# Attention and butterfly feed-forward on one core: turned maxima on VectorE, preparation in single banks, wider transfers, maxima ahead of scores

## The chip, the cores and the metric

The kernel runs on one core of one Trainium2 chip. The metric is device microseconds of one execution; a run's time is the span from the first to the last instruction plus a little around it. TensorE (PE in the profile, PEld its weight loads), VectorE (DVE), ScalarE (ACT), GpSimd (POOL) and SyncE (SP) have a queue each and meet only at semaphores.

## What is computed

```python
x = x + layernorm(attention(layernorm(x)))     # x: (4, 1024, 128), 16 heads of 8, softmax over 1024 keys
x = x + layernorm(ffn(layernorm(x)))           # 128 -> 512, butterfly (9 stages), gelu, butterfly (9), 512 -> 128

qkv = x @ W_qkv + b_qkv
energy = einsum('bqhe,bkhe->bqhk', q, k)
attn = softmax(energy, axis=-1) / sqrt(128)
out = einsum('bihv,bvhd->bihd', attn, v) @ W_out + b_out
```

## The kernel before

**Units and steps.** Attention is cut into 32 units: 4 batches, two halves of 512 queries each, four groups of 4 heads (`u = b*8 + half*4 + g`). A unit has 8 steps, one for each 128 keys, so that there are 256 steps `s`. In a step TensorE makes the transposed scores of 128 keys against 512 queries for 4 heads, in two pairs (`score_pair(s, 0)` and `(s, 1)`, two heads side by side on the upper and lower half of the rows), each into two of three PSUM banks that go round (`SCORE_BANKS`, the ring `scores`). ScalarE takes the exponential of each bank (`pr`). `weigh_v(s - 1, 0)` and `(s - 1, 1)` multiply the step before with the values, and the sums of a unit grow in PSUM bank 5; in the first step of a unit the whole width of 512 is done in part 0, otherwise each part does 256. When a unit is done, ScalarE copies bank 5 away (`copy_o`), between the second and the third exponential of the next unit's first step.

**Maxima.** The exponentials need each query's maximum. It is subtracted inside the score matmul: `qx` and `kx` have 64 rows a head; 48 hold high and low parts of q and k, two more (`SROWS`) the negated maximum in two parts against rows of ones in `kx`. So maxima are made 13 steps ahead (`LEAD`): `max_pair(c, k)` makes the same scores untransposed into pairs of banks (`MAX_BANKS`), VectorE reduces each pair (`reduce`), and after a unit's 16 reductions `chain` negates, rounds and takes the rest. TensorE turns the 32 columns (`turn_m`), ScalarE copies them (`copy_m`), and two DMAs lay them into `qx` (`load_m_rows`).

**Order on TensorE.** In each step: scores 0, maxima 0, weigh 0, scores 1, maxima 1, weigh 1. In one step of each unit `turn_m` follows, and in steps 9, 11, 13 and 15 of a batch one preparation of the next batch: turning the normed input (`xt`), projecting k, q and v. A preparation takes a pair of banks from the ring of the maxima.

**Transfers.** k and q are stored to DRAM in parts and loaded again in the row order of `kx` and `qx`; SP's queue holds them in program order: for unit u it loads unit u + 3, stores the sums of u - 1, lays the maxima of u + 1, and at u % 8 = 2 stores the next batch's k and q. Before the first step come the projections of batch 0, its stores and loads, and 13 steps of maxima alone. GpSimd norms the inputs and works through the butterfly of the feed-forward weights (`butterfly`) during the first third. A feed-forward part follows attention (from 855 us).

## Time and profile before

| | |
|---|---|
| three runs | 937.17, 934.87, 937.10 us (median 937.1) |
| the profiled execution | 939.06 us, of which 937.3 us are its span |
| mean granted TensorE clock | 0.939 of 2.4 GHz |
| TensorE / VectorE / ScalarE / GpSimd busy | 84% / 79% / 69% / 23% of the span |
| first scores | 85.43 us after the start |
| one unit without a preparation | 22.2 us |

The shares are means over a start of 85 us, 256 steps of attention and some 80 us of feed-forward; none of them says which engine sets the pace in a step. Start times of the same instruction one round apart do.

### The profile page before, as it was taken

The numbers are of one execution on the slowest core, as the hardware profiler recorded it, in microseconds if no ns is written. First come the engines' busy times: TensorE is split into PE (matmuls) and PEld (weight loads), VectorE is DVE, ScalarE is ACT, GpSimd is POOL, SyncE is SP. The second block draws the span as 40 slices with busy tenths as digits, with TensorE's granted clock in tenths as the row PEclk, the third lists the DMA queues.
The fourth block names the chain that finished last, engine by engine and source line by source line (L and its number), as shares of the span: only waits on it lengthen the run. The fifth ranks groups of instructions, "written<-read, shape, count | busy, mean of one in ns | idle before, by whom it ended". The sixth has DMA issues, their size and how long they took to land.

```text
span 937.3 us, 17293 instructions
## 1 busy us (share of the span) xinstructions
PE 790.5 (84%) x6596; PEld 319.8 (34%) x6596; DVE 739.7 (79%) x994; ACT 644.6 (69%) x1216; POOL 214.5 (23%) x232
## 2 busy tenths in 40 slices
PE   4154987988999889999999889989989999899995
PEld 2021323333333333333333323333333333345874
DVE  5884867899888768888888678888888888736763
ACT  2001855777888757888887578788788888876774
POOL 5221999997000300000000000000000000012664
PEclk9555988999999989999999889999999999999998
DMA  4223112533111002211110013011100000001101
GB/s 137 105 87 120 61 46 83 174 127 104 42 39 39 16 16 83 84 33 41 41 41 16 13 29 135 13 46 44 43 30 16 16 17 16 20 26 34 49 22 46
DMA packets 26836, 50.38 MB, mean 54 GB/s; under 512 B 3331, under 2 KB 13828, under 8 KB 25734
## 3 DMA queue, kind: packets, MB, share of 16 engines
q1 hardware_dynamic: 22934, 38.66, 13.2%
q0 software_dynamic: 2592, 9.44, 3.0%
q10 hardware_dynamic: 1232, 1.20, 0.4%
q8 instruction: 53, 0.87, 0.4%
q14 instruction: 25, 0.20, 0.1%
HBM read 31.73 MB, written 17.04 MB: 52 GB/s over the span
## 4 chain that ended last, share of the span: by engine, by line
PE 73%; ACT 8%; DVE 6%; issue 6%; DMA 5%; SPq 1%; POOL 1%; ACTq 0%; POOLq 0%; DVEq 0%
PE ps L1033 27%; PE ps L1015 25%; PE ps L1003 11%; ACT pr L633 7%; DVE mx L764 3%; PE ps L1166 2%; PE ps L1160 2%; DMA q_parts<-qkp 1%; PE ps L1056 1%; DMA qx<-q_parts 1%; DMA qx<-mrow 1%; SPq L313 1%; DMA k_parts<-qkp 1%; DVE qkp L797 1%; PE ps L1102 1%
## 5 line engine op out<-in xcount | busy, mean ns | idle before, releaser
L764 DVE TENSOR_REDUCE mx<-ps 128x2 f32<-128x1024 f32 x512 | 625.3, 1225 | 128.8 <-PE ps L1003 122.5
L633 ACT ACTIVATE pr<-ps 128x512 f32<-128x512 f32 x1024 | 556.0, 595 | 133.4 <-PE ps L1015 133.4
L1015 PE MATMUL ps<-qx,kx 64*128 64x512 f32 x1024 | 260.8, 495 | 78.3 <-ACT pr L633 67.7
L1033 PE MATMUL ps<-pr,vst 128*9 128x256 f32 (+1 forms) x3840 | 319.0, 405 | 0.0
L1003 PE MATMUL ps<-kx,qx 62*128 62x512 f32 x1024 | 230.4, 426 | 44.1 <-DMA kx<-k_parts 21.1
L1015 PEld LDWEIGHTS ps<-qx,kx 64*128 64x128 f32 x1024 | 109.6, 186 | 312.8 <-ACT pr L633 259.4
L1003 PEld LDWEIGHTS ps<-kx,qx 62*128 62x128 f32 x1024 | 114.5, 198 | 60.3 <-DVE mx L764 21.5
L516 POOL TENSOR_TENSOR ve<-mv,eps_c 128x8 f32<-128x8 f32 (+1 forms) x17 | 3.5, 204 | 531.5 <-DVE mv L873 525.4
L1033 PEld LDWEIGHTS ps<-pr,vst 128*9 128x9 f32 x3840 | 57.2, 88 | 173.1 <-issue 106.7
L619 ACT COPY osb<-ps 128x512 f32<-128x512 f32 x32 | 18.7, 585 | 38.1 <-PE ps L1033 38.1
L599 ACT COPY mrow<-ps 32x128 f32<-32x128 f32 x32 | 8.1, 254 | 51.4 <-PE ps L1042 51.3
L437 POOL TENSOR_SCALAR xn<-x_all,mv,rstd 128x128 f32<-128x128 f32 x24 | 18.7, 787 | 79.1 <-PE ps L966 79.1
L1166 PE MATMUL ps<-wdn,wst 128*128 128x128 f32 x256 | 32.6, 278 | 0.8 <-ACT wst L653 0.8
L1166 PEld LDWEIGHTS ps<-wdn,wst 128*128 128x128 f32 x256 | 30.1, 192 | 2.4 <-ACT wst L653 2.0
L1160 PE MATMUL ps<-x1t,up_y 128*128 128x512 f32 (+1 forms) x80 | 30.3, 516 | 0.0
L472 POOL TENSOR_TENSOR bf_t<-dn_y,wst 128x512 f32<-128x512 f32 x18 | 26.7, 1484 | 4.7 <-DMA wst<-L_ffn_down_weights 3.8
L653 ACT ACTIVATE wst<-ps,bup 128x512 f32<-128x512 f32 (+1 forms) x40 | 22.0, 598 | 6.1 <-PE ps L1160 6.0
L472 POOL TENSOR_TENSOR bf_t<-up_y,wst 128x512 f32<-128x512 f32 x16 | 24.1, 1508 | 0.8
L472 POOL TENSOR_TENSOR bf_t<-row_y,wst 1x512 f32<-1x512 f32 x16 | 23.8, 1487 | 1.3
L524 POOL TENSOR_TENSOR rs<-ve,neghalf 128x8 f32<-128x8 f32 (+1 forms) x17 | 22.9, 1348 | 1.8 <-POOL nm L519 0.8
L1160 PEld LDWEIGHTS ps<-x1t,up_y 128*128 128x128 f32 x80 | 14.2, 190 | 9.9 <-issue 9.5
L700 DVE MEMSET kx<- 32x2048 f32 (+1 forms) x4 | 13.9, 3472 | 4.4 <-issue 3.1
(101 smaller groups left out, 376.0 us busy)
## 6 DMA issues: line engine op xcount, KB each, us to landing
kx<-k_parts SPq DMA_DIRECT2D x32, 256.0 KB
qx<-q_parts SPq DMA_DIRECT2D x62, 128.0 KB, 3.1
q_parts<-qkp SPq DMA_DIRECT2D x28, 256.0 KB
wst<-L_ffn_up_weights POOLq DMA_DIRECT2D x9, 512.0 KB, 4.3
wst<-L_ffn_down_weights POOLq DMA_DIRECT2D x9, 512.0 KB, 4.7
k_parts<-qkp SPq DMA_DIRECT2D x6, 512.0 KB
o_sums<-osb SPq DMA_DIRECT2D x128, 18.0 KB
o_in<-o_sums SPq DMA_DIRECT2D x16, 144.0 KB
```

Source lines behind the costliest of these rows:

```text
L437: last = nc.gpsimd.tensor_scalar(xn[:, t, :], x_all[:, b * KT + t, :], mv[:, b, t, 0:1], rstd[:, b, t:t + 1], ALU.subtract, ALU.mult)
L472: then(nc.gpsimd.tensor_tensor(bf_t[0:rows, r, :].rearrange("p (n o j) -> p n o j", o=2, j=stride), y[:, :, r:r + 1, :].to_broadcast(shape ...
L524: nc.gpsimd.tensor_tensor(rs3[:, norms, :], ve3[:, norms, :], neghalf[:, 0:rows * BT].rearrange("p (r t) -> p r t", t=BT), ALU.pow).then_i ...
L619: nc.scalar.copy(osb[:, u % 2, :], ps[:, 5, :]).then_inc(o_bank_free, 1)
L633: nc.scalar.activation(pr[:, 2 * (s % 2) + n // 2, n % 2, :], ps[:, SCORE_BANKS[scores.place("s", s, n)], :], ACT.Exp).then_inc(exp_done, 1)
L653: nc.scalar.activation(gt[:, c, start:start + n], ps[:, bank, start:start + n], ACT.Gelu, bias=bup[:, c:c + 1]).then_inc(gelu_done, 1)
L764: nc.vector.tensor_reduce(mx[:, c // STEPS % 2, :, c % STEPS, k], ps[:, MAX_BANKS[maxima.place("max", c, k)], :], AX.X, ALU.max).then_inc( ...
L1003: nc.tensor.matmul(banks[:, side, :], side_rows(qx, SROWS, side)[:, g, j, t * P:(t + 1) * P], side_rows(kx, SROWS, side)[:, g, j, k * 512: ...
L1015: nc.tensor.matmul(ps[:, SCORE_BANKS[scores.place("s", s, 2 * j + side)], :], side_rows(kx, ROWS, side)[:, g, j, kt * P:(kt + 1) * P], sid ...
L1033: last = nc.tensor.matmul(ps[32 * h:32 * h + VW, 5, t], vst[:, b % 2, kt, g, h, :], pr[:, 2 * (s % 2) + h // 2, h % 2, t], start=(kt == 0) ...
L1160: nc.tensor.matmul(ps[:, bank, start:start + n], up_y[:, 0, c * P:(c + 1) * P], x1t[:, start:start + n], start=True, stop=True).then_inc(h ...
L1166: last = nc.tensor.matmul(ps[:, 5, tt * P:(tt + 1) * P], gt[:, c, tt * P:(tt + 1) * P], wdn[:, c, :], start=(c == 0), stop=(c == HC - 1))
```

## The change

- **The maxima are turned by VectorE.** `chain` negates into a tile of 128 x 32 and a VectorE transpose turns it in blocks; GpSimd makes the two parts (`split_m`); two DMAs store them to DRAM (`m_dram`) and, when these have landed, two more lay them into `qx`. `turn_m` and `copy_m` go.
- **Preparation in single score banks.** A batch's preparation is cut into eight pieces of 512 columns, each in one bank of the ring of the scores, at steps 10 to 26 of the batch before. ScalarE reads a piece, and GpSimd splits k and q or adds the bias of v (`split_piece`). Five pieces of batch 1 are made among the first 13 steps of maxima, three in the first steps. The stores follow at u % 8 = 4.
- **Transfers.** The columns of the projections are ordered anew, so that the outermost dimension of the stores of k and q counts 16 and not 2 or 8; q is stored three times and not four; a load is cut into four of 16 rows each. The first batch is stored whole.
- **Start.** The ones of `kx` for groups 1 to 3 are copied by ScalarE and not set by VectorE; ScalarE does it ahead of the copy for which TensorE waits before the first maxima. The first maxima rows are laid from ScalarE's queue during the 13 steps.
- **Order.** In each step: maxima 0, scores 0, weigh 0, maxima 1, scores 1, weigh 1. GpSimd's butterfly is spread, five operations a unit.

```diff
+PIECES_OF_BATCH = (("xt", 0), ("xt", 1), ("k", 0), ("k", 1), ("v", 0), ("v", 1), ("q", 0), ("q", 1))
+PIECE_STEPS = (10, 12, 14, 17, 19, 21, 23, 26)
+FIRST_PIECE_STEPS = (3, 5, 7, 9, 11, LEAD + 1, LEAD + 3, LEAD + 5)
...
-            def store_k(b, g0, g1, done):
+            def store_k(b):
                 for i in range(PARTS):
-                    sp.wait_ge(part1_ready if i == 0 else part2_ready, parts_of(b, 0))
-                    sp.dma_start(k_dram[b, g0:g1, :, i].rearrange("g s e j t -> (g s) (e j) t"),
-                                 qkp[g0 * 32:g1 * 32, 1, i, :].bitcast(FP32)).then_inc(done, 16)
-
-            def store_q(b, half, g0, g1, done):
-                for i in range(PARTS):
-                    sp.wait_ge(part1_ready if i == 0 else part2_ready, parts_of(b, 1 + half))
-                    for rep in range(PARTS):
...
+                for n in range(PARTS + 1):
+                    if b == 0:
+                        sp.wait_ge(part2_ready if n == 1 else part1_ready, parts_of(1 + half))
+                    elif n == 0:
+                        sp.wait_ge(piece_split, splits_before(piece_of("q", b, half) + 1))
+                    sp.dma_start(q_dram[b, half, :, :, n].rearrange("g s e j t -> (e j) (g s) t"),
+                                 qkp[:, 0, n % 2, half * QH:(half + 1) * QH].bitcast(FP32)
+                                 ).then_inc(q_stored[half], 16)
...
-                    sp.dma_start(side_rows(kx, PROD, side)[:, g].rearrange("r j t -> r (j t)").bitcast(FP32),
-                                 k_dram[b, g:g + 1, side].rearrange("o i e j t -> o (i e) (j t)")
-                                 .to_broadcast([PARTS, PARTS * D, 2 * N])).then_inc(k_loaded[g], 16)
+                    for rep in range(PARTS):
+                        r0 = side * HALF + rep * PARTS * D
+                        sp.dma_start(kx[r0:r0 + PARTS * D, g].rearrange("r j t -> r (j t)").bitcast(FP32),
+                                     k_dram[b, g, side].rearrange("i e j t -> (i e) (j t)")).then_inc(k_loaded[g], 16)
 
             def load_q(b, half, g):
...
-                sp.wait_ge(m_copied, u + 1)
+                sp.wait_ge(m_part2, u + 1)
+                for i in range(PARTS):
+                    sp.dma_start(m_dram[u, i].rearrange("c a r -> a c r"), mparts[:, u % 2, i, :].bitcast(FP32)
+                                 ).then_inc(m_stored, 16)
+                sp.wait_ge(m_stored, MLOAD * (u + 1))
                 for side in range(2):
-                    sp.dma_start(qx[side * HALF + SROWS:side * HALF + ROWS, u % NG]
-                                 .rearrange("i j t -> i (j t)").bitcast(FP32),
-                                 mrow[side * MCOLS // 2:(side + 1) * MCOLS // 2, :]).then_inc(m_loaded[u % 2], 16)
+                    sp.dma_start(m_rows(u, side), m_of_side(u, side)).then_inc(m_loaded[u % 2], 16)
 
...
-                if u % (2 * NG) == 2 and b < B:
-                    store_k(b, 0, NG, k_stored)
-                    store_q(b, 0, 0, NG, q_stored[0])
-                    store_q(b, 1, 0, NG, q_stored[1])
+                if u % (2 * NG) == 4 and b < B:
+                    store_k(b)
+                    store_q(b, 0)
+                    store_q(b, 1)
...
+            def split_piece(n):
+                (kind, half), b = PIECES_OF_BATCH[n % NPIECES], n // NPIECES + 1
+                if kind == "xt":
+                    return
+                pool.wait_ge(piece_read, n + 1)
...
+                                        ).then_inc(piece_split, 1)
+
+            def split_m(u):
+                pool.wait_ge(mchain, CH * (u + 1))
+                if u > 1:
+                    pool.wait_ge(m_stored, MLOAD * (u - 1))
+                nc.gpsimd.tensor_copy(mparts[:, u % 2, 0, :], mt[:, :]).then_inc(m_part1, 1)
+                pool.wait_ge(m_part1, u + 1)
+                nc.gpsimd.tensor_tensor(mparts[:, u % 2, 1, :], mt[:, :], mparts[:, u % 2, 0, :].bitcast(FP32),
+                                        ALU.subtract).then_inc(m_part2, 1)
...
+                if c % STEPS == 0 and c > 0:
+                    split_m(c // STEPS - 1)
+                if piece_at(c) is not None:
+                    split_piece(piece_at(c))
...
+            act.wait_ge(ones_ready, 2)
             for side in range(2):
-                act.dma_start(side_rows(qx, PROD, side)[:, 0].rearrange("r j t -> r (j t)").bitcast(FP32),
-                              q_dram[0, 0, 0, side].rearrange("i r e j t -> (i r e) (j t)")).then_inc(q_loaded[0], 16)
+                rows = slice(side * HALF + PROD, side * HALF + ROWS)
+                nc.scalar.copy(kx[rows, 1:NG, :, :].rearrange("p g j t -> p g (j t)"),
+                               kx[rows, 0:1, :, :].rearrange("p g j t -> p g (j t)").bitcast(FP32)
+                               .to_broadcast([ROWS - PROD, NG - 1, 2 * N])).then_inc(ones_copied, 1)
             act.wait_ge(setup_mm, 2)
...
+            def read_piece(n):
+                (kind, half), b = PIECES_OF_BATCH[n % NPIECES], n // NPIECES + 1
+                bank = ps[:, SCORE_BANKS[scores.place("piece", n)], :]
+                act.wait_ge(piece_mm, n + 1)
...
-                                         ).then_inc(part1_ready, 1)
+                    nc.scalar.copy(xt[:, half * QH:(half + 1) * QH], bank).then_inc(piece_read, 1)
+                    return
+                if (n - 2) % NPIECES not in (0, 1) and n >= 2:
+                    act.wait_ge(piece_split, splits_before(n - 1))
+                if kind == "v":
+                    nc.scalar.copy(fresh[:, n % 2, :], bank).then_inc(piece_read, 1)
+                else:
...
+                    act.wait_ge(m_part2, 1)
+                    for i in range(PARTS):
+                        act.dma_start(m_dram[0, i].rearrange("c a r -> a c r"), mparts[:, 0, i, :].bitcast(FP32)
+                                      ).then_inc(m_stored, 16)
+                    act.wait_ge(m_stored, MLOAD)
+                    for side in range(2):
+                        act.dma_start(m_rows(0, side), m_of_side(0, side)).then_inc(m_loaded[0], 16)
             act.wait_ge(o_bank_free, 1)
...
+            def make_piece(n):
+                (kind, half), b = PIECES_OF_BATCH[n % NPIECES], n // NPIECES + 1
+                before = scores.before("piece", n)
+                place_read(before)
+                bank = SCORE_BANKS[scores.place("piece", n)]
...
                 if kind == "v":
-                    for t in range(KT):
-                        last = project_v(t, numbers[t // 4], t % 4)
-                    last.then_inc(v_mm, 1)
+                    for t in range(4):
+                        last = project_v(4 * half + t, bank, t)
+                    last.then_inc(piece_mm, 1)
+                else:
+                    nc.tensor.matmul(ps[:, bank, :], wqk[:, "qk".index(kind), :], xt[:, half * QH:(half + 1) * QH],
+                                     start=True, stop=True).then_inc(piece_mm, 1)
...
             for c in range(LEAD):
                 max_pair(c, 0)
                 max_pair(c, 1)
-            turn_m(0)
+                if piece_at(c) is not None:
+                    make_piece(piece_at(c))
             for s in range(TOTAL):
-                score_pair(s, 0)
                 if s + LEAD < TOTAL:
...
+                score_pair(s, 0)
                 if s > 0:
                     weigh_v(s - 1, 0)
-                score_pair(s, 1)
                 if s + LEAD < TOTAL:
                     max_pair(s + LEAD, 1)
+                score_pair(s, 1)
                 if s > 0:
                     weigh_v(s - 1, 1)
                 if s == TOTAL - 1:
                     project_out(2)
                     transpose_x1(0)
-                if unit_of_m(s) is not None:
-                    turn_m(unit_of_m(s))
-                if prepared(s) is not None:
-                    prepare(*prepared(s))
+                if piece_at(s + LEAD) is not None:
+                    make_piece(piece_at(s + LEAD))
                 beside_attention(s - (TOTAL - 11))
...
+                    if u == 0:
+                        dve.wait_ge(zeros_ready, 5)
+                    nc.vector.tensor_reduce(negm[:, 0:HG * QT].rearrange("p (s c) -> p s c", s=2), mx[:, u % 2, :, :, :],
+                                            AX.X, ALU.max, negate=True).then_inc(mchain, 1)
+                    dve.wait_ge(mchain, u * CH + 1)
+                        dve.wait_ge(m_part2, u)
+                    nc.vector.transpose(mt[:, :], negm[:, :]).then_inc(mchain, 1)
+
+            for c in range(TOTAL + 1):
+                for k in range(2):
+                    if c < TOTAL:
+                        reduce(c, k)
+                    if c % STEPS == 0 and c > 0:
+                        chain(c // STEPS - 1, k)
```

## Rows read from the trace of the kernel before

**Rows 1.** The page: the chain that ended last, by engine.
```profile
PE 73%; ACT 8%; DVE 6%; issue 6%; DMA 5%; SPq 1%; POOL 1%; ACTq 0%; POOLq 0%; DVEq 0%
```

**Rows 2.** Timeline of an ordinary step: start, duration, instruction, idle before and releaser.
```profile
257.50 0.50 PE L1015 MATMUL ps<-qx,kx 64*128 64x512 f32 x2
...
258.01 1.09 ACT L633 ACTIVATE pr<-ps 128x512 f32<-128x512 f32 x2 [0.16 <-PE ps L1015]
...
258.75 0.50 PE L1015 MATMUL ps<-qx,kx 64*128 64x512 f32 x2
```

**Rows 3.** Timeline of a step near the end, where no maxima are left to make.
```profile
850.40 0.50 PE L1015 MATMUL ps<-qx,kx 64*128 64x512 f32 x2 [0.23 <-ACT pr L633]
...
851.65 0.50 PE L1015 MATMUL ps<-qx,kx 64*128 64x512 f32 x2 [0.20 <-ACT pr L633]
...
852.08 0.12 PEld L1033 LDWEIGHTS ps<-pr,vst 128*9 128x9 f32 x8 [0.24 <-ACT pr L633]
```

**Rows 4.** Timeline where ScalarE copies a unit's sums: with maxima, without.
```profile
264.99 0.50 PE L1015 MATMUL ps<-qx,kx 64*128 64x512 f32 x2
...
267.57 0.49 PE L1015 MATMUL ps<-qx,kx 64*128 64x512 f32 x2 [1.30 <-ACT pr L633]
...
832.20 0.50 PE L1015 MATMUL ps<-qx,kx 64*128 64x512 f32 x2 [0.22 <-ACT pr L633]
...
834.54 0.50 PE L1015 MATMUL ps<-qx,kx 64*128 64x512 f32 x2 [0.21 <-ACT pr L633]
```

**Rows 5.** Timeline of TensorE around a turn of the maxima.
```profile
254.52 0.50 PE L1015 MATMUL ps<-qx,kx 64*128 64x512 f32 x2
...
255.74 0.28 PE L1042 MATMUL ps<-ident,mparts 128*32 128x128 f32 x1
256.25 0.50 PE L1015 MATMUL ps<-qx,kx 64*128 64x512 f32 x2 [0.23 <-ACT pr L633]
```

**Rows 6.** The chain: the wide weighing of units 1, 11, 12, 19.
```profile
113.19 0.98 PE ps L1033 x8
...
372.40 0.97 PE ps L1033 x8
...
394.61 0.97 PE ps L1033 x8
...
566.96 0.97 PE ps L1033 x8
```

**Rows 7.** The chain: a preparation's turning and its projection of k.
```profile
314.31 1.04 PE ps L966 x8
...
320.80 1.91 PE ps L1056 x4
```

**Rows 8.** Timeline of the start, PE, ACT's queue and DVE.
```profile
18.68 2.58 ACTq L586 DMA_DIRECT2D q_parts<-qkp  x4
...
31.36 1.59 ACTq L590 DMA_DIRECT2D qx<-q_parts  x2
...
41.95 1.22 PE L1003 MATMUL ps<-kx,qx 62*128 62x512 f32 x4 [21.10 <-DMA kx<-k_parts]
...
43.28 18.17 DVE L764 TENSOR_REDUCE mx<-ps 128x2 f32<-128x1024 f32 x16
...
63.62 1.22 PE L1003 MATMUL ps<-kx,qx 62*128 62x512 f32 x4 [3.58 <-DMA qx<-q_parts]
...
85.43 0.80 PE L1015 MATMUL ps<-qx,kx 64*128 64x512 f32 x2 [10.38 <-DMA qx<-mrow]
```

**Rows 9.** Groups by line: ScalarE's copy of 1024 columns.
```profile
L605 ACT COPY xt<-ps 128x1024 f32<-128x1024 f32 x3 | 3.0, 1013 | 0.5 <-PE ps L966 0.5
```

**Rows 10.** Windows: us, busy PE, PEld, DVE, ACT, POOL; clock, DMA share, GB/s.
```profile
8.00:14.00 6.00, 4.03 (x14) 3.06 (x15) 2.32 (x10) 1.17 (x2) 1.70 (x2) 1.00 1.16 309
...
269.00:274.00 5.00, 4.45 (x44) 1.71 (x40) 4.50 (x5) 3.94 (x9) 0.00 (x0) 1.00 0.13 52
42.00:63.00 21.00, 12.30 (x32) 4.47 (x32) 19.42 (x28) 0.00 (x0) 8.99 (x11) 0.50 0.24 79
```

**Rows 11.** DMA issues: KB each, median us from issue to landing.
```profile
out<-x_all SPq DMA_DIRECT2D x8, 256.0 KB, 2.3
```

More of the change, by code:

```diff
@@ L90, in pair, with piece @@
             maxima.add(("max", c, k), "max", 2 * c + k + 1)
+    def piece(c):
+        if piece_at(c) is not None:
+            scores.add(("piece", piece_at(c)), "piece", piece_at(c) + 1)
     for c in range(LEAD):
         pair(c)
-    scores.add(("m", 0), "m", 1)
+        piece(c)
     for s in range(TOTAL):
@@ L99, in count_rings @@
             pair(s + LEAD)
-        u, what = unit_of_m(s), prepared(s)
-        if u is not None:
-            scores.add(("m", u), "m", u + 1)
-        if what is not None:
-            counts[by[what[0]]] += 1
-            maxima.add(what, by[what[0]], counts[by[what[0]]])
+        piece(s + LEAD)
     return scores, maxima
@@ L455, in _, with butterfly_op @@
             batch_xn(1)
-            steps = [0]
-            def then(ins):
-                ins.then_inc(bf_step, 1)
-                steps[0] += 1
-                pool.wait_ge(bf_step, steps[0])
-            def butterfly(y_in, y_out, w, stride, rows, transposed):
+            nc.gpsimd.memset(negm[:, :], 0.0).then_inc(zeros_ready, 1)
+            def butterfly_op(n, part, y_in, y_out, w, stride, rows, transposed, done):
                 nb = HID // (2 * stride)
@@ new lines, in _ @@
+            for c in range(TOTAL + 1):
[3 more added lines that the diff above has]
+                    split_piece(piece_at(c))
+                if c == LEAD + 2:
+                    pool.wait_ge(exp_scores, 1)
+                    load_stage(0)
+                    load_stage(1)
+                    pool.wait_ge(w_ffn_loaded, 16 * N_FFN_W)
+                    pool.wait_ge(setup_copied, 2)
+                if c > 2 * STEPS and 2 <= c % STEPS < 7 and bf_done < BF_STEPS - 2:
+                    butterfly_step(bf_done)
+                    bf_done += 1
+                for b in range(2, B):
+                    if c == (b - 1) * BATCH - 3 * STEPS + 7:
+                        batch_xn(b)
@@ L810, in _ @@
-            for c in range(LEAD):
-                max_step(c, 0)
-                max_step(c, 1)
-            for s in range(TOTAL):
-                if s + LEAD <= TOTAL + 1:
-                    max_step(s + LEAD, 0)
-                if s > 0 and prepared(s - 1) is not None:
-                    read_prepared(*prepared(s - 1))
-                if s + LEAD <= TOTAL:
-                    max_step(s + LEAD, 1)
+                        dve.wait_ge(m_part2, u)
+                    nc.vector.transpose(mt[:, :], negm[:, :]).then_inc(mchain, 1)
@@ L821, in _ @@
+            for c in range(TOTAL + 1):
+                for k in range(2):
[3 more added lines that the diff above has]
+                        chain(c // STEPS - 1, k)
             dve.wait_ge(w_out_loaded, 32)
@@ L989, in place_read @@
                     by, count = before
[L990 to L991 removed]
+                    pe.wait_ge({"max": max_read, "exp": exp_done, "piece": piece_read}[by], count)
             def max_pair(c, k):
@@ L1037, in weigh_v @@
                     last.then_inc(pv_done, 1)
[L1039 to L1048 removed]
+            def make_piece(n):
[3 more added lines that the diff above has]
+                bank = SCORE_BANKS[scores.place("piece", n)]
                 if kind == "xt":
                     pe.wait_ge(xn_ready, b + 2)
[L1051 to L1062 removed]
+                    transpose4(bank, xn, 4 * half).then_inc(piece_mm, 1)
+                    return
+                pe.wait_ge(piece_read, piece_of("xt", b, 1) + 1)
+                if kind == "v":
+                    for t in range(4):
+                        last = project_v(4 * half + t, bank, t)
+                    last.then_inc(piece_mm, 1)
+                else:
+                    nc.tensor.matmul(ps[:, bank, :], wqk[:, "qk".index(kind), :], xt[:, half * QH:(half + 1) * QH],
+                                     start=True, stop=True).then_inc(piece_mm, 1)
             def feedforward_weights():
```

301 lines of the change are left out of this document (136 added, 165 removed).

## The prediction, made before the result

> **What bounds the kernel now.** I read the page first, then start times in the timeline, because shares mislead here. The page's chain gives 73% to TensorE [rows 1], which invites the reading that TensorE sets the pace. The timeline of an ordinary step says otherwise. One pair of scores starts at 257.50 and the next at 258.75: a half step is 1.25 us, and TensorE is dense in it [rows 2]. But near the end of attention no maxima are made any more, TensorE has that much less to do, and the next pair still starts 850.40 to 851.65, 1.25 us later, now with an idle gap put down to ScalarE [rows 3]. So the half step is a loop through two engines: 0.51 us from the scores to their exponentials (257.50 to 258.01), and 0.74 for the first exponential (two take 1.09) and the signal that its bank may be written again. Three score banks for pairs of two allow no more overlap. The order of the maxima is not in that loop.
>
> Eight steps at 2.5 us would be 20.0 us. A unit takes 22.21 (372.40 to 394.61) [rows 6]. The other 2.2 us are three places: the sums' copy, where scores follow after 2.58 us and not 1.25 (264.99 to 267.57) [rows 4]; the turn of the maxima, 1.73 (254.52 to 256.25) [rows 5]; and the wide first weighing, the remaining 0.4. Outside ordinary units, unit 1's wide weighing to unit 19's is 453.8 us for 18 units, where 18 x 22.21 would be 399.8 [rows 6]. So three preparations, with what GpSimd's butterfly disturbs in their neighbourhood, cost 54.0 us. Before all that stand 85.43 us of start, in which TensorE waits 21.10 us for k, 3.58 for q and 10.38 for the maxima rows [rows 8].
>
> **The change part by part.** *Order in a step.* Scores, weighing and maxima are the same instructions, and the loop is untouched: nothing per half step. What could change that: the weighing now follows the scores directly and needs the exponentials of the pair before. Where there are no maxima, the weighing starts 0.43 us after the scores (851.65 to 852.08), and that start is already put down to ScalarE [rows 3]; the next scores stay on time. Behind it come the maxima, some 0.24 us of TensorE's time (the 2.58 against 2.34 below), and the gap that they have to fit is 0.20 to 0.23 [rows 3]. It fits with nothing to spare. I take 0. The bounds are a half step shorter by 0.04 (0.24 less 0.20, if the scores' weights load under the maxima) and a step longer by 0.10 (half of the gap lost to the wait).
>
> *The sums' copy.* ScalarE waits there for the last weighing of the unit, and maxima stand in front of it now. In the new order they don't. The same place without maxima costs 2.34 (832.20 to 834.54) against 2.58 [rows 4]: 0.24 us in 30 units, **7.2 us**.
>
> *The turn.* TensorE's transpose and ScalarE's copy leave the loop; 1.73 becomes 1.25 [rows 5]: 0.48 in 31 units, **14.9 us**. VectorE has an extra transpose but loses two small operations; its reductions run at 18.17/16 = 1.14 us each when nothing holds them [rows 8], so 0.11 of each 1.25 is spare and some 0.3 us a unit is hidden by it. If that cover went, it would cost 0.3 x 31 = 9 us. GpSimd's two small operations stand ahead of its butterfly in a unit, so nothing waits behind them but SP. SP now waits for the stored maxima with its queue blocked behind it: next in it are the sums' store, due a unit later, and after unit 4 the stores of the next batch. A unit's issues in SP's queue grow from ten to sixteen at most, 16 x 0.8 = 13 us of a unit's 21.5.
>
> The new way of the maxima rows is longer. Counted from the step in which a unit's reductions end: scores to the second maxima about 1.0, those 0.4, reduction and turn about 1.5, two GpSimd operations about 1, together 3.9 us. Then store and load. An issue takes 1.59/2 = 0.8 [rows 8], and 256 KB land in 2.3 [rows 11], so 0.8 + 2.3 twice is 6.2, together 10.1 us. The scores that need them come five steps later, 12.5 us. So it is hidden with 2.4 us to spare: 0. No row has a store in 128-byte runs; the nearest landing is that 2.3, and the slowest side is taken up as a rival. The Trainium skill speaks against this part: "DMA: Bandwidth & Descriptors", Specifications, puts full rate at 512 B and more, with read-modify-write below, and its Rules for kernel authors call transfers under 64 KB mostly overhead. By that page the path would be longer than the sum above by an amount that no row here shows.
>
> *Preparation.* Turning 1024 columns took TensorE 1.04, projecting them 1.91 [rows 7]; half of each is a piece: 0.52 and 0.95, with about 0.1 for the change-over 0.6 and 1.05. A piece stands between two pairs of scores, so it delays them by its own length; ScalarE's read of it (0.6 to 0.7 us) falls into that delay, as its exponentials would have to wait for the scores anyway. I price v as k, same columns. A batch is 2 x 0.6 + 6 x 1.05 = 7.5. Two batches come in the steps, 15.0; of batch 1 three pieces, one of them priced twice for a clock that still stands at 0.50 [rows 10], 4.2. So 54.0 becomes 19.2: **34.8 us**. The bounds: nothing gained on the projections themselves, so 54 stays if a piece costs what a preparation costs in waits (a third of 54 is 18 a batch); or all of it hidden. I take the price by TensorE's time, as the pieces touch neither VectorE nor the banks of the maxima. ScalarE may not read a piece before GpSimd has split the one two pieces earlier; that lies four or five steps back, over 10 us, and hides the split. If GpSimd were later than that, by its butterfly, ScalarE's exponentials would wait behind the read.
>
> *Start.* A load of k moved 52 GB/s with 0.13 of the 16 DMA engines busy, two of them; x came at 309 with all [rows 10]. An outermost count of 16 puts the stores and loads of k and q on all. Batch 0's stores, 1.8 MB, take 5.8 us at 309 GB/s from 18.68 on [rows 8]: 24.5. Four loads of q issue in 4 x 0.8 = 3.2: 27.7. Then ScalarE copies 6144 ones twice; 1024 columns take 1.01 [rows 9], so 6.1 is the upper bound and 5.1 what the columns alone take; I use 5.4, 10.8 in all, and 0.6 for the copy behind it, which releases TensorE: 39.1 instead of 41.95. In the old kernel that ScalarE time did not exist; it eats most of what the transfers give. From there 1.3 to the first reduction and 26 x 1.14 = 29.6: 70.0. The clock stood at 0.50 in this stage with TensorE busy 12.30 of 21.00 us [rows 10], so five pieces at twice TensorE's time (2 x 1.04 + 3 x 1.9 = 7.8) go half into the gaps: 4. That is 74.0 for the last reduction of the lead; the scores need only the one before it. The 3.58 us for q are gone, and the maxima rows are laid meanwhile (ready at about 73). First scores at 74.0, not 85.43: **11.4 us**. Bounds: 70 (pieces all hidden) and 81 (stores at half that rate, pieces not hidden).
>
> *Rest.* The tail and the feed-forward are the same instructions: 0.
>
> *Sum:* 7.2 + 14.9 + 34.8 + 11.4 = 68.3. The profiled execution took 939.06, so 870.8; it lies 2.0 above the median of the three runs, by which the sum gives 868.8. I say **870 us**.
>
> **The rivals.**
> 1. *The weighing stalls.* With no maxima between, it waits for the exponentials of the pair before, and the maxima behind it push the next scores out: 0.10 in each of 243 steps, 24 us: 894. For it: that start is already put down to ScalarE [rows 3]. Against: the half step stayed 1.25 there.
> 2. *Slower: the maxima rows come late.* They go through DRAM, SP and two landings. From 12.5 us on each us is paid in 31 units; the sum's 68.3 are used up 2.2 us later, so it decides from a path of 14.7 us where I have 10.1. At 16 us it is 3.5 x 31 = 108 us lost: 978. For it: two landings in a row, the first in 128-byte runs. Against: 12.5 us is long beside a landing of 2.3 [rows 11]. By the rules of the Trainium skill named above, short runs and small transfers cost more than their bytes, which is this case.
> 3. *Preparation costs in waits.* Pieces in the loop's own banks wait for ScalarE, for GpSimd's split of an earlier piece, for xt. If each costs twice its time on TensorE, near the 18 a batch of before, 19 us of the gain are gone: 889.
> 4. *The loop gets shorter.* Weights of the scores load under the maxima: 0.04 x 2 x 243 = 19 us: 851.
> 5. *The transfers do not matter:* ScalarE's copy of the ones keeps the first scores at 81: 877, within the forecast's own range.
>
> **How the numbers follow.** The forecast (with rival 5) 0.60, own range 858 to 884; rival 1 0.13; rival 2 0.09, of which 0.06 on the slow side of 937 and 0.03 between; rival 3 0.11; rival 4 0.07. The likeliest gives 870. From 852 to 900 holds the forecast and rivals 1 and 3, about 0.82. A measurement of this kernel tells 0.3% (3 us) from no change: faster 0.92, the same 0.02 (rival 2 near break-even), slower 0.06.
>
> **What would show it.** Half steps still 1.25 us with weighing right behind the scores; scores to scores 2.34 at the sums' copy and 1.25 where the turn was; a unit of 21.5. A piece's step about 0.6 or 1.05 longer, no drop of the clock around it. First maxima near 39, first scores near 74, with ScalarE's two long copies ahead. No score waiting for the maxima rows in any unit: if one does in every unit, the prediction is wrong altogether; if units take over 22, its first step is.

## The result, and the profile after

The changed kernel takes **867.3 us** (median of 4 runs, 865.95 to 868.95) where the kernel before took 936.0 (4 runs beside it, 931.62 to 937.17). The ratio is 0.926, with a 95% interval from 0.924 to 0.929. The profiled execution took 866.02 us, its span 864.2.

The page of the changed kernel, its head and the chain by engine (which answers to [rows 1]):

```profile
span 864.2 us, 17436 instructions
...
PE 771.4 (89%) x6564; PEld 344.6 (40%) x6564; DVE 709.0 (82%) x954; ACT 655.2 (76%) x1201; POOL 259.7 (30%) x327
...
PEclk9557999999999999999999999999999999999999
...
PE 83%; ACT 8%; issue 4%; DVE 4%; POOL 1%; DMA 1%; ACTq 0%; POOLq 0%; DVEq 0%
```

TensorE's share of the chain has grown from 73% to 83%, and after the start the clock row has no dip left. The share alone would again suggest that TensorE sets the pace; the steps say something finer.

The timeline of the changed kernel around a turn and then around the sums' copy of unit 13 (start, duration, instruction, idle before and releaser; L1060 makes scores, L1078 weighs, L692 copies the sums), which answers to [rows 2, 4, 5]:

```profile
352.45 0.44 PE L1060 MATMUL ps<-qx,kx 64*128 64x512 f32 x2
352.59 0.20 DVE L855 STREAM_TRANSPOSE mt<-negm 128x32 f32<-128x32 f32 x1
...
353.44 1.07 SPq L361 DMA_DIRECT2D m_rows<-mparts  x2
...
353.71 0.43 PE L1060 MATMUL ps<-qx,kx 64*128 64x512 f32 x2
...
354.96 0.42 PE L1060 MATMUL ps<-qx,kx 64*128 64x512 f32 x2
...
355.93 0.53 SPq L365 DMA_DIRECT2D qx<-m_rows  x2
...
363.69 0.42 PE L1060 MATMUL ps<-qx,kx 64*128 64x512 f32 x2
...
364.72 0.59 ACT L692 COPY osb<-ps 128x512 f32<-128x512 f32 x1 [0.77 <-PE ps L1078]
365.21 1.09 ACT L711 ACTIVATE pr<-ps 128x512 f32<-128x512 f32 x2
365.95 0.50 PE L1060 MATMUL ps<-qx,kx 64*128 64x512 f32 x2 [0.87 <-ACT pr L711]
```

Pair to pair is 1.25 us (353.71 to 354.96), also at the turn, where it had been 1.73. At the sums' copy it is 2.26 (363.69 to 365.95) where it had been 2.58. The wide weighing of each unit shows the unit's length and the preparations:

```profile
101.84 1.04 PE L1078 MATMUL ps<-pr,vst 128*9 128x512 f32 x8
...
366.38 1.05 PE L1078 MATMUL ps<-pr,vst 128*9 128x512 f32 x8
...
387.85 1.04 PE L1078 MATMUL ps<-pr,vst 128*9 128x512 f32 x8
...
501.14 1.05 PE L1078 MATMUL ps<-pr,vst 128*9 128x512 f32 x8
```

A unit takes 21.47 (366.38 to 387.85). Unit 1 to unit 19 is 399.3 us where it had been 453.8 [rows 6]; 18 x 21.47 would be 386.5, so the pieces in it cost 12.8. These are fifteen of the sixteen pieces of two batches; the last one is made at 506, in unit 19, which is 1.06 longer for it: 13.9 for two batches.

What the old preparations did shows in the kernel before, first in the clock row of its page, then in its waits (who waited for whom, us in total, times, longest; L1003 makes the maxima, L797 is VectorE's split of k and q):

```profile
PEclk9555988999999989999999889999999999999998
...
PE ps L1003 <- DVE qkp L797: 5.8, 6, 1.0
```

In all three stretches with a preparation the granted clock falls to 0.50, for 41 us between unit 1 and unit 19 (six windows, among them 344.9 to 355.1 and 518.9 to 525.7); in the changed kernel it is 1.00 from 79 to 860. And the start, from the timeline (it answers to [rows 8]):

```profile
27.05 10.64 ACT L666 CAST kx<-kx 32x6144 fp32r<-32x6144 f32 x2 [9.22 <-issue]
...
37.71 0.59 ACT L670 COPY dn_y<-ps 128x512 f32<-128x512 f32 x1
...
38.35 1.22 PE L1048 MATMUL ps<-kx,qx 62*128 62x512 f32 x4 [19.02 <-ACT dn_y L670]
...
73.56 0.40 PE L1060 MATMUL ps<-qx,kx 64*128 64x512 f32 x2
```

First maxima at 38.35, released by ScalarE, first scores at 73.56 where they had been at 85.43. By stretches, with the prediction's terms laid out over them (a copy 0.24, a turn 0.48, a preparation 18 before and 7.5 after, of which the last piece, 1.05, lies in the last row; 4.2 for the first three pieces; start and scores from the timelines):

| stretch | before | after | found | predicted |
|---|---|---|---|---|
| to the first scores | 85.4 | 73.6 | -11.9 | -11.4 |
| first nine steps | 27.0 | 27.9 | +0.8 | +3.5 |
| unit 1 to unit 19 | 453.8 | 399.3 | -54.5 | -53.0 |
| from there to the end | 371.1 | 363.5 | -7.6 | -7.4 |

The rows found add up to 73.1 us, as this is the difference of the two profiled executions (939.06 and 866.02); the medians differ by 68.7. The predicted 68.3 is thus 4.8 short of the executions that the rows come from, and that it agrees with the medians to 0.4 is in part luck.

### The profile page after: what moved, and what is told of

Read it like the earlier page. It is cut to its first block, busy times and chain, and to the rows that moved or that the text cites. A ratio compares the mean times of both kernels' runs of the same rounds, so it can differ in the third digit from the quotient of the medians.

```text
span 864.2 us, 17436 instructions
## 1 busy us (share of the span) xinstructions
PE 771.4 (89%) x6564; PEld 344.6 (40%) x6564; DVE 709.0 (82%) x954; ACT 655.2 (76%) x1201; POOL 259.7 (30%) x327
## 4 chain that ended last, share of the span: by engine, by line
PE 83%; ACT 8%; issue 4%; DVE 4%; POOL 1%; DMA 1%; ACTq 0%; POOLq 0%; DVEq 0%
PE ps L1078 32%; PE ps L1048 22%; PE ps L1060 18%; ACT pr L711 5%; PE ps L1203 3%; PE ps L1197 2%; DVE mx L840 2%; PE ps L1099 2%; ACT kx L666 1%; PE ps L1004 1%; PE ps L1140 1%; PE ps L1009 1%; DMA q_parts<-qkp 1%; PE ps L1127 1%; POOL rs L593 0%
## 5 line engine op out<-in xcount | busy, mean ns | idle before, releaser
L1078 PE MATMUL ps<-pr,vst 128*9 128x256 f32 (+1 forms) x3840 | 311.6, 396 | 0.0
L1048 PE MATMUL ps<-kx,qx 62*128 62x512 f32 x1024 | 259.2, 505 | 28.1 <-ACT dn_y L670 19.0
L1060 PE MATMUL ps<-qx,kx 64*128 64x512 f32 x1024 | 225.2, 424 | 44.8 <-ACT pr L711 44.7
L1048 PEld LDWEIGHTS ps<-kx,qx 62*128 62x128 f32 x1024 | 98.0, 189 | 253.9 <-issue 206.0
L1060 PEld LDWEIGHTS ps<-qx,kx 64*128 64x128 f32 x1024 | 109.2, 184 | 95.0 <-ACT pr L711 73.8
L551 POOL CAST mparts<-mt 128x32 fp32r<-128x32 f32 x32 | 6.7, 211 | 415.9 <-DVE mt L855 415.9
L1078 PEld LDWEIGHTS ps<-pr,vst 128*9 128x9 f32 x3840 | 57.0, 88 | 118.5 <-issue 62.3
L692 ACT COPY osb<-ps 128x512 f32<-128x512 f32 x32 | 18.8, 586 | 24.4 <-PE ps L1078 24.4
L542 POOL CAST qkp<-fresh 128x512 fp32r<-128x512 f32 x12 | 7.3, 612 | 74.5 <-ACT fresh L685 74.5
L685 ACT ACTIVATE fresh<-ps,bqk 128x512 f32<-128x512 f32 x12 | 8.3, 688 | 15.3 <-PE ps L1099 15.3
```

Source lines behind the costliest of these rows:

```text
L692: nc.scalar.copy(osb[:, u % 2, :], ps[:, 5, :]).then_inc(o_bank_free, 1)
L1048: nc.tensor.matmul(banks[:, side, :], side_rows(qx, SROWS, side)[:, g, j, t * P:(t + 1) * P], side_rows(kx, SROWS, side)[:, g, j, k * 512: ...
L1060: nc.tensor.matmul(ps[:, SCORE_BANKS[scores.place("s", s, 2 * j + side)], :], side_rows(kx, ROWS, side)[:, g, j, kt * P:(kt + 1) * P], sid ...
L1078: last = nc.tensor.matmul(ps[32 * h:32 * h + VW, 5, t], vst[:, b % 2, kt, g, h, :], pr[:, 2 * (s % 2) + h // 2, h % 2, t], start=(kt == 0) ...
```

## The experiments

Twelve kernels were run, each beside the kernel before, which gave medians of 935.1 to 936.9. Differences below are to the changed kernel's 867.3; a kernel's own runs lie within 0.3 to 8 us of each other, those of seven kernels within 2.

**The order, undone and alone.** In the changed kernel:

```diff
+                score_pair(s, 0)
                 if s + LEAD < TOTAL:
                     max_pair(s + LEAD, 0)
-                score_pair(s, 0)
```

and the same for pair 1.

> The changed kernel with the scores put ahead of the maxima again in each step; everything else stays. Loop theory (a half step is scores to exponentials to scores, 1.25 us; the order matters only at the 30 places of the sums' copy, where maxima would stand ahead of the last weighing again): about 0.24 to 0.3 us in 30 units, 7 to 9 us slower than the changed kernel's 867, so 874 to 876; half step still 1.25. Rival, the weighing stalls in the new order: 0.10 in 243 steps less, so some 24 us faster, 843. Rival, the order does nothing at all: within 2 us of 867.

The second kernel has the reverse of this edit in the kernel before.

> The kernel before with the new order of a step alone; turn, preparation and transfers as before. Loop theory: 7 to 9 us faster than the kernel before's 936, so 927 to 929; units 21.9 instead of 22.2. Rival, the order only helps once the turn has left TensorE (in the old kernel TensorE's transpose stands behind the maxima at the turn): within 2 us of 936. Rival, the order carries most of the gain: 900 or less.

Measured: 875.2 us (+7.9; ratio to before 0.934, 0.931 to 0.938) for the old order, 929.3 (ratio 0.992, 0.988 to 0.995; -7.6 to the runs beside it) for the order alone. Units tell it without the noise of the whole: 21.72 with the old order against 21.47, 21.94 with the order alone against 22.21. Both times it is 0.25 to 0.27 a unit, and both times at one place. The timeline of the changed kernel in the old order, where ScalarE copies the sums:

```profile
366.25 0.50 PE L1060 MATMUL ps<-qx,kx 64*128 64x512 f32 x2
366.56 0.41 PE L1048 MATMUL ps<-kx,qx 62*128 62x512 f32 x2
366.91 0.62 PE L1078 MATMUL ps<-pr,vst 128*9 128x256 f32 x8
367.59 0.58 ACT L692 COPY osb<-ps 128x512 f32<-128x512 f32 x1 [1.00 <-PE ps L1078]
...
368.82 0.50 PE L1060 MATMUL ps<-qx,kx 64*128 64x512 f32 x2 [1.30 <-ACT pr L711]
```

The maxima stand ahead of the last weighing, ScalarE waits 1.00 and not 0.77, and the next pair comes after 2.57. The ordinary half step is 1.25 in all four kernels: the weighing does not stall in the new order.

**The maxima left out.** In `max_pair` and in `reduce`:

```diff
+                if c >= 2 * STEPS:
+                    return
```

> The changed kernel with the maxima of units 2 to 31 left out: neither their matmuls nor VectorE's reductions are done, and later units take the maxima of the first two. Turn, rows through DRAM, scores, exponentials and weighing stay. Loop theory: half step stays 1.25, the step at the sums' copy about as it is, so the attention loses next to nothing and the total stays within about 10 us of 867 (855 to 867). TensorE theory (TensorE is busy 89% of the time and sets the step): without some 0.24 us a half step of matmuls it falls to about 1.0, 0.24 x 2 x 240 = 115 us less: about 750. VectorE theory (its reductions at 1.14 each hold the half step): also far below 867.

Measured: **881.8 us**, 14.5 more than with the maxima, which none of the three theories had. The timeline of this kernel (its scores are L1066, its weighing L1084) has the loop's half step, and the idle time that the maxima had filled:

```profile
348.21 0.50 PE L1066 MATMUL ps<-qx,kx 64*128 64x512 f32 x2 [0.20 <-ACT pr L711]
348.64 0.62 PE L1084 MATMUL ps<-pr,vst 128*9 128x256 f32 x8
...
349.46 0.49 PE L1066 MATMUL ps<-qx,kx 64*128 64x512 f32 x2 [0.20 <-ACT pr L711]
```

1.25 us with 0.20 idle: the half step is not TensorE's, and not VectorE's, which does nothing there. An ordinary unit is even a little shorter, 21.2 us and not 21.47; what was lost lies mostly in eight others, whose mean granted clock is 0.75 to 0.85 (24.23 us and 0.79 from 528.69 to 552.92). It shows in a window of attention (us, busy PE, PEld, DVE, ACT, POOL, granted clock, DMA share, GB/s), in this kernel:

```profile
400.00:550.00 150.00, 123.50 (x1022) 38.47 (x1014) 2.55 (x13) 119.42 (x221) 13.57 (x23) 0.92 0.18 41
```

and close up, where the clock falls:

```profile
302.00:304.00 2.00, 0.70 (x10) 0.21 (x2) 0.00 (x0) 1.54 (x3) 1.68 (x3) 0.96 0.05 8
304.00:306.00 2.00, 2.00 (x10) 0.13 (x8) 0.00 (x0) 1.11 (x3) 1.53 (x1) 0.50 0.76 235
```

In 302 to 304 TensorE was busy 0.70 of 2.0 us, and then it stands at 0.50 of full speed, the lower of its two levels, 1.2 GHz and not 2.4. To see whether that is the whole loss, the next kernel keeps the matmuls and leaves out only VectorE's reductions:

```diff
-                if c >= 2 * STEPS:
-                    return
-                place_read(maxima.before("max", c, k))
+                if c <= 2 * STEPS:
+                    place_read(maxima.before("max", c, k))
```

> The changed kernel with VectorE's reductions of units 2 to 31 left out, but the matmuls that make their maxima kept; later units take the maxima of the first two. It stands beside the run without both, which kept the half step of 1.25 but came to 882 us at a granted clock of 0.917, with stretches at half clock. Clock theory (that loss is TensorE's clock, given up because TensorE has gaps without the maxima): with the matmuls back the granted clock is near 0.97 again, half step 1.25, total 860 to 868. Rival, the loss came from VectorE's absence or from the shortened chain of the maxima: stays near 880. VectorE theory (the reductions pace the steps): half step below 1.22, total below 850.

Measured: 867.2 us, and the same window:

```profile
400.00:550.00 150.00, 140.70 (x1256) 56.96 (x1248) 2.39 (x12) 123.75 (x228) 12.99 (x23) 1.00 0.22 47
```

So two things are shown at once. The reductions of 30 units, 480 of the 512 that keep VectorE busy for 622 us, cost nothing: without them the time is the same. And matmuls that fill the loop's gap keep the clock; without them it is lost in some units. The Trainium skill, "TensorE: Matmul & The Clock Gate", Part 1, describes the lower rate as the state at rest and activity as what lifts it; the windows agree, 1.00 with the matmuls and 0.92 without.

**A loosened loop.** Each score waits for its own bank only, not the pair for both:

```diff
                 for side in range(2):
                     place_read(scores.before("s", s, 2 * j + side))
-                for side in range(2):
                     nc.tensor.matmul(ps[:, SCORE_BANKS[scores.place("s", s, 2 * j + side)], :],
```

> The changed kernel with the wait for the second of a pair's score banks moved between the two matmuls, so that the first score of a pair waits only for an exponential half a step older. Loop theory: the loop through the first exponential of the pair before is loosened, and the next limit shows: TensorE's own dense work at about 1.21 a half step (1.25 less 0.04) or VectorE's reductions at 1.14: 243 x 2 x 0.04 to 0.09 = 19 to 44 us less, 823 to 848. Rival, the second score still needs that exponential and the pair no longer runs side by side on TensorE: same or up to 0.2 us a half step worse, 867 to 960.

Measured: 856.5 us, 10.9 less, which neither the theory (823 to 848) nor the rival had. An ordinary step is 2.46 and not 2.50, a unit 21.2 and not 21.47: 0.02 a half step, where the expectation took 0.04 to 0.09. That TensorE now sets the 1.23 can't be read from its busy share, which is 10.00 of 10.00 us from 349 to 359 in this kernel and in the changed one alike. It follows from the end, where no maxima are left: there this kernel's step falls to 2.21 (737.31 to 739.52, scores to scores), while the changed kernel's stays at 2.49 (744.57 to 747.06). So with the loop loosened the maxima lengthen the step, and not by VectorE, whose reductions run at 1.14 where nothing holds them [rows 8]. Loop and TensorE are only 0.02 apart.

**The sums' copy, later.**

```diff
-                    if n == 1 and s % STEPS == 0 and s > 0:
+                    if n == 3 and s % STEPS == 0 and s > 0:
```

> The changed kernel with ScalarE's copy of the sums after the fourth exponential of its step and not after the second, so that it no longer waits there for the weighing that follows the second pair's scores. Theory (what is left of the stall at that place is that wait and the copy in front of two exponentials): second pair to next scores falls from 2.27 to about 1.3, and 0.3 to 0.7 us of it comes back as a wait of the next wide weighing; net 0.3 to 0.7 us in 30 units, total 846 to 858. Rival, the wide weighing pays all of it back: 867.

Measured: 851.2 us, 16.1 less. The timeline at the same place:

```profile
336.10 0.42 PE L1060 MATMUL ps<-qx,kx 64*128 64x512 f32 x2
...
337.33 0.43 PE L1060 MATMUL ps<-qx,kx 64*128 64x512 f32 x2
337.50 0.59 ACT L692 COPY osb<-ps 128x512 f32<-128x512 f32 x1
...
338.23 1.05 PE L1078 MATMUL ps<-pr,vst 128*9 128x512 f32 x8 [0.47 <-ACT osb L692]
```

The 2.26 is 1.23 now, and 0.47 of it comes back as a wait of the wide weighing for the copy. Net, a unit loses 0.59.

**The turn, put back as a dummy** (the ring and the two instructions only):

```diff
+                if turn_at(s) is not None:
+                    u = turn_at(s)
+                    place_read(scores.before("m", u))
+                    nc.tensor.transpose(ps[0:32, SCORE_BANKS[scores.place("m", u)], 0:P], ident[:, 0:32],
+                                        ident[:, :]).then_inc(m_turned, 1)
```

with ScalarE's copy of 32 x 128 behind the exponentials of that step.

> The changed kernel with the old turn's places put back as a dummy: in the fourth step before each unit TensorE again transposes 32 columns (of the identity, its result is not used) into the next bank of the scores' ring, and ScalarE copies it away; the maxima themselves go on through VectorE, GpSimd and DRAM as in the change. Theory of the prediction (the turn cost its place in the ring, 0.48 us in 31 units): pair to pair there 1.73 again instead of 1.25, 14 to 15 us slower, 881 to 882. Rival, a place in the ring costs nothing and the old turn's price was VectorE's and ScalarE's chain ahead of it: within 2 us of 867.

Measured: 882.4 us, 15.1 more. Around the dummy (L1199 transposes, L1075 makes scores):

```profile
360.95 0.44 PE L1075 MATMUL ps<-qx,kx 64*128 64x512 f32 x2
...
361.88 0.28 PE L1199 MATMUL ps<-ident 128*32 128x128 f32 x1
...
362.62 0.49 PE L1075 MATMUL ps<-qx,kx 64*128 64x512 f32 x2
```

1.67 from pair to pair, a unit 21.94: a place in the ring between two pairs costs 0.42 there and 0.07 in the pair behind, although TensorE works 0.28 at it.

**Shorter pieces.**

```diff
-                    nc.tensor.matmul(ps[:, bank, :], wqk[:, "qk".index(kind), :], xt[:, half * QH:(half + 1) * QH],
+                    nc.tensor.matmul(ps[:, bank, 0:P], wqk[:, "qk".index(kind), :], xt[:, half * QH:half * QH + P],
```

and one of four projections of v.

> The changed kernel with the k, q and v pieces of batches 1 and 2 computed for a quarter of their columns (128 of 512; the rest of what ScalarE reads is stale); ScalarE's reading, GpSimd's splits, the turning pieces and all transfers stay. Theory of the prediction (a piece delays the scores by TensorE's own time): a piece's step grows by 0.35 and not 1.05, 12 pieces x 0.7 = 8.4 us, and 1 to 3 us in the lead and the first steps: 856 to 858. Second theory (the piece's place is held by ScalarE's 0.69 us of reading beside two exponentials of 0.5 each): by 0.43 and not 1.05, 12 x 0.62 = 7.4: 857 to 859. Rival, a piece costs waits and not columns: same, 867.

Measured: 857.6 us, 9.7 less (8.3 between the profiled executions, of which 2.4 ahead of the first scores, at 71.16, and some 5.7 in the units with the twelve pieces; 7.4 or 8.4 were expected there). Steps with a v or q piece take 2.91 to 2.98, 0.43 more than an ordinary one, and the step behind 0.07 more; full pieces take 1.05 more. Beside one of the changed kernel's pieces, that of k (L1099):

```profile
288.48 0.44 PE L1060 MATMUL ps<-qx,kx 64*128 64x512 f32 x2
...
289.40 1.12 PE L1099 MATMUL ps<-xt,wqk 128*128 128x512 f32 x2
...
290.56 0.69 ACT L685 ACTIVATE fresh<-ps,bqk 128x512 f32<-128x512 f32 x1 [0.56 <-PE ps L1099]
290.79 0.40 PE L1060 MATMUL ps<-qx,kx 64*128 64x512 f32 x2
```

So a full piece is paid by TensorE's time, as the first theory has it, down to a floor of about 0.43 that the second names: the quarter piece stops there, not at 0.35. The dummy turn, with 0.24 us of ScalarE and not 0.6 to 0.7, stops at nearly the same 0.42, so the floor belongs to the place in the ring; that ScalarE's reading sets it is not shown.

**The maxima rows, made later.** Two more trips, each waited for:

```diff
                 sp.wait_ge(m_stored, MLOAD * (u + 1))
+                for n in range(2):
+                    sp.dma_start(m_way[n][u]..., (m_dram if n == 0 else m_way[0])[u]...).then_inc(m_moved[n], 16)
+                    sp.wait_ge(m_moved[n], 16 * u)
```

> The changed kernel with two more trips of each unit's maxima rows from DRAM to DRAM, each waited for, between the store and the load. The path measured in the changed kernel is 7.9 us of the 12.5 that it has. Theory (slack of 4.6 us, and beyond it each us is paid in 31 units): a trip of an issue of 0.5 and 2.3 to land, 2.8 us, twice makes 13.5 us, 1.0 late, about 31 us slower, 898; with trips of 2.3 or less, no change at all, 867. Rival, the rows were on the path already, hidden in the units' 21.46: 867 + 31 x 5.6 = 1040. Rival, the rows may come far later than 12.5 us: 867 with trips of any length.

Measured: 886.4 us, 19.0 more. The timeline of one unit's rows in this kernel (L363 stores, L367 are the trips, L372 loads):

```profile
359.75 1.19 SPq L363 DMA_DIRECT2D m_rows<-mparts  x2
...
362.36 0.53 SPq L367 DMA_DIRECT2D m_way<-m_rows  x1
...
364.33 0.53 SPq L367 DMA_DIRECT2D m_way<-m_way  x1
...
366.38 0.53 SPq L372 DMA_DIRECT2D qx<-m_way  x2
```

A trip takes 2.0 us (362.36 to 364.33 to 366.38), so the load starts 4.0 later. In this unit the scores still come in time; in others they wait, a little as at 347.19 or long as at 752.84 (start, duration, what TensorE waited for):

```profile
347.19 0.49 PE L1067 MATMUL ps<-qx,kx 64*128 64x512 f32 x2
...
752.84 0.80 PE L1067 MATMUL ps<-qx,kx 64*128 64x512 f32 x2 [4.91 <-DMA qx<-m_way]
```

By the expectation trips of 2.3 or less would have cost nothing. But the slack is not the same in all units: 4.0 us use it up in 11 of 31, and in the other 20 they don't. In ten units the first pair comes 0.2 to 2.5 late and in one 5.1, some 12 us in all. Behind the two longest waits the clock stands at 0.50 for 7 and 4 us (392.6 to 400 and 752.8 to 757), which has a part in the remaining 7; the rest of these is open.

**The start.** ScalarE's ones behind its small copy:

```diff
+            act.wait_ge(setup_mm, 2)
+            nc.scalar.copy(dn_y[:, 1, :], ps[:, 4, :]).then_inc(setup_copied, 1)
             act.wait_ge(ones_ready, 2)
             for side in range(2):
...
-            act.wait_ge(setup_mm, 2)
-            nc.scalar.copy(dn_y[:, 1, :], ps[:, 4, :]).then_inc(setup_copied, 1)
```

> The changed kernel with ScalarE's two copies of the ones moved behind the small copy that releases TensorE's first maxima; nothing else. Theory (the start is set by ScalarE's chain, as TensorE's 19 us of waiting for that copy say): first maxima about 10 us sooner, near 28, first scores near 64, total 857 to 859. Rival, the k and q transfers are as late as that: first maxima no sooner than 33, total 862 or more. Rival, the lead is set by VectorE or the pieces later on: same, 867.

Measured: 865.3 us, 2.1 less; the theory had 8 to 10, and the first rival holds. First maxima in this kernel:

```profile
27.19 0.58 ACT L664 COPY dn_y<-ps 128x512 f32<-128x512 f32 x1 [9.20 <-issue]
...
36.05 1.22 PE L1048 MATMUL ps<-kx,qx 62*128 62x512 f32 x4 [16.56 <-DMA qx<-q_parts]
```

ScalarE is done at 27.8, and then q holds TensorE until 36.05. The windows of the changed kernel say why (columns as above; the last three are clock, DMA share, GB/s):

```profile
20.00:24.00 4.00, 0.00 (x0) 0.00 (x0) 3.75 (x23) 0.00 (x0) 1.62 (x3) 1.00 0.88 279
...
32.00:36.00 4.00, 0.00 (x0) 0.00 (x0) 0.00 (x0) 3.98 (x2) 4.00 (x6) 0.50 0.96 129
```

The stores ran at 279 GB/s with a DMA share of 0.88, the loads at 129 with one of 0.96. The last kernel of the start has the loads of k on two engines, as before:

```diff
-                    for rep in range(PARTS):
-                        r0 = side * HALF + rep * PARTS * D
-                        sp.dma_start(kx[r0:r0 + PARTS * D, g]..., k_dram[b, g, side]...)
+                    sp.dma_start(side_rows(kx, PROD, side)[:, g]..., k_dram[b, g:g + 1, side]
+                                 .to_broadcast([PARTS, PARTS * D, 2 * N]))
```

> The changed kernel with the loads of k on two of the 16 DMA engines again, as in the kernel before. Theory (ScalarE's copies of the ones hide the transfers of the first batch): same within 2 us, 867; k lands late in its queue but before 38 us. Rival, the transfers are what moved the start: first maxima again near 42, some 4 us or more slower, 871 and up.

Measured: 877.7 us, 10.4 more. First maxima come at 38.85, on ScalarE as the theory has it, and still the rival is right on the time, by another way than it named. The waits of this kernel from 15 to 85 us (who waited for whom, us in total, times, longest), and its first scores:

```profile
POOL qkp L541 <- DMA q_parts<-qkp: 37.4, 1, 37.4
...
ACT fresh L681 <- DMA m_rows<-mparts: 13.2, 1, 13.2
...
PE ps L1059 <- DMA qx<-m_rows: 6.6, 1, 6.6
```

SP's later q stores stand behind the loads of k in its queue (issued at 51.97, not 36.63), GpSimd's split of a piece waits 37.4 for them, the split of the maxima behind it starts at 75.80, and the first scores wait for their rows: 80.80, not 73.56. Most of the rest lies at unit 14, whose first scores wait 1.82 us for their rows (at 393.62), with the clock at 0.61 behind it (393.6 to 398). The rule of the Trainium skill, "DMA: Bandwidth & Descriptors", Rules for kernel authors, that a leading broadcast of c copies keeps a transfer on c engines, is seen here: 55 GB/s at a share of 0.13 in 32 to 36 us, against 129 at 0.96.

**Three edits together:** own bank for each score, the later copy of the sums, ScalarE's ones behind its small copy.

> The changed kernel with three edits together that were run alone: own bank for each score (856.5 alone), the sums' copy after the fourth exponential (851.2 alone) and ScalarE's ones behind its small copy (865.3 alone). If the gains add: 10.9 + 16.1 + 2.1 = 29, 838. If own bank and the later copy draw on the same stall: 845 to 848. Unlikely, if TensorE's 1.23 a half step is a floor for all: 31 units x 20.3 would be the least a unit can take with its wide weighing, about 835.

Measured: **838.9 us** (838.36 to 839.49; ratio to before 0.896, 0.893 to 0.899), 28.4 less than the changed kernel. The gains add; a unit is 20.7 (329.92 to 350.58, first scores to first scores), above the floor that the expectation named. In one unit the maxima rows come late, as shorter steps leave their path less time: at 710.25 the scores of unit 30 wait 1.39 us for them.

## Why the prediction held

**The loop.** Right: 1.25 stayed wherever the waits of the scores did, with VectorE idle too, and giving the loop slack shortened it to the 1.23 that TensorE's own work takes. The first and fourth rivals did not come: no stall (the old order cost 7.9), no shorter loop. The order could only pay at the copy. There the prediction's 0.24 is 0.32 in the pair, of which 0.07 goes in a later pair (1.32 in the step behind), so 0.25: 7.2 us predicted, 7.9 and 7.6 measured.

**The turn.** Right: 14.9 us predicted, 15.1 for the dummy, 0.42 and 0.07 in two pairs and not 0.48 in one. That the rest of the turn costs nothing is seen in the unit's 21.47 (21.5 predicted).

**The maxima rows.** Right that they are hidden (no scores of the changed kernel wait for them); the path was mis-sized. Store and load together were put at 6.2, with issues of 0.8; store to load takes 2.5 (353.44 to 355.93) and the pair of issues 1.07 and 0.53. The slack that was put at 2.4 is about 4 in the units that two trips just delay, and more in the others; by that the 10.1 was about 8.5, an estimate (12.5 less 4.0). The second rival has every late us paid in 31 units. Two trips bring the path to about its 12.5 us, and then 11 units pay; a path of 14.7, where it would decide, was not tried. The Trainium skill's rule, "DMA: Bandwidth & Descriptors", Rules for kernel authors, that a transfer under 64 KB is mostly overhead, agrees with the 2.0 us of a trip of one unit's rows (32 KB) beside the 2.3 of a load of 256 KB [rows 11]; that it would make the path longer than the sum did not come.

**Preparation.** Right in the price of a piece, large by 1.1 in all: 15.0 for two batches, 13.9 found. Full pieces of k, q and v cost the 1.05 predicted and those of xt 0.58. The second piece of k stands in the step behind the sums' copy, where without a piece TensorE waits 0.54 us for ScalarE, and costs 0.55; that is 1.0 of the 1.1. The third rival did not come, but the short pieces show its floor: a quarter of the columns still costs 0.43. The 54.0 on the other side of the term was read off as a sum, and the prediction names no clock in it. By rows of either level, a wide weighing of 1.89 us at 0.50 (76.75 in the changed kernel) and of 1.04 at 1.00, the 41 us at 0.50 cost at most some 18 of the 54, an estimate. No run puts the old preparation back, so what else made it cost 18 a batch, VectorE's split or the butterfly, stays open.

**First steps.** The term of 4.2 for the first three pieces was large: they cost 2.6. The clock is back at 1.00 from 80 on (0.63 from 76 to 80), and the one that was priced twice takes 0.51 (79.08 to 80.84, scores to scores, less 1.25), the others 1.05 each. What the clock took was not in the sum on either side: the changed kernel loses 1.3 at its first wide weighing (3.06 us from scores to scores, 76.02 to 79.08, and later 1.74), the kernel before 2.3 in its first two steps, 3.18 and 4.55 us long at a clock of 0.50 and 0.59. So the net was +0.8 and not +3.5.

**Start.** 73.56 where 74.0 was predicted, by a chain of which one link was wrong. ScalarE's two copies took 10.64 and released TensorE at 38.3, as worked out. But for the loads of k and q only the issue was counted, up to 27.7, and no term for their landing; they ran at 130 GB/s, and q held TensorE until 36.05 where ScalarE did not. The two ends lay 2.3 us apart, so that the missing term was covered, by luck; with ScalarE's copies out of the way only these 2.3 were gained. The fifth rival has the same flaw from the other side: transfers do matter, by 10.4 us, but through SP's queue and the maxima rows.

## What to carry to other kernels

Look for the place where an extra instruction of a busy engine disappears and the period stays: that is the loop, and only what stands in it pays. A transfer or a copy found to be hidden is hidden behind one thing at a time: work out the second-latest as well, as it sets what removing the latest can give. And before work is taken from TensorE, look whether it fills a gap that another engine's loop leaves; empty gaps can cost more than the work, by the clock, as they did here when the maxima were left out (14.5 us).

## What the hardware showed beyond that

Less work on TensorE was slower: 881.8 us without the maxima of 30 units, 867.3 with them, at a mean granted clock of 0.917 against 0.968 in the profiled executions. DMA engines at a share of about 0.9 moved 279 GB/s in the stores of the start and 130 in the loads behind them; why the loads are slower per engine was not tried.
